# Another order of ranking, row additions and digit copies in a block of expert retrieval

### Which function is being tuned?

```python
q = (xn @ w_q.T).reshape(b, n, 2, h, kd).transpose(2, 0, 1, 3, 4)
sim = jnp.einsum('pbnhd,hkpd->pbnhk', q, keys)
s, i = jax.lax.top_k(sim, k)                     # 8 best of 64 keys, for each of two halves
all_scores = (sx[..., :, None] + sy[..., None, :]).reshape(b, n, h, k * k)
all_idx = (ix[..., :, None] * nk + iy[..., None, :]).reshape(b, n, h, k * k)
scores, pk = jax.lax.top_k(all_scores, k)        # 8 best of 64 pairs
idx = jnp.take_along_axis(all_idx, pk, axis=-1)
w_down = key_in[idx]
w_up = key_out[idx]
o = jnp.einsum('bnd,bnhkd->bnhk', inputs, w_down)
o = jax.nn.gelu(o, approximate=False) * jax.nn.softmax(scores, axis=-1)
return jnp.einsum('bnhk,bnhkd->bnd', o, w_up)
```

### What was edited?

VectorE now ranks a tile's keys and pairs together (`select`). After the second tile's gate it ranks the next block's first tile, adds the rows of the present first tile, ranks the next block's second tile, settles the next block's first tile, and adds the present second tile's rows. `coords`, `delta` and `expo` exist twice, and `upper` gets a buffer of its own. GpSimd places the picks of both tiles of the next block in one turn, and ScalarE takes both exponentials of the next block at the end of a turn. TensorE transposes the first tile's picks after three groups of `down` instead of eight, the second tile's right after the first tile's weights, ahead of the next scores; the next block's second scores come after a quarter of the second `up` instead of half. ScalarE copies the picks' digits (`uv`) from the transposed tile; VectorE keeps the copies of the shares (`part`).

```diff
-        coords = sb("b_coords", [P, 2, PICKS], U32)
+        coords = [sb(f"b_coords{t}", [P, 2, PICKS], U32) for t in range(2)]
-        delta = sb("b_delta", [P, H, TOP])
-        expo = sb("b_expo", [P, H, TOP])
+        delta = [sb(f"b_delta{t}", [P, H, TOP]) for t in range(2)]
+        expo = [sb(f"b_expo{t}", [P, H, TOP]) for t in range(2)]
-        upper = coords[:, 0, :].bitcast(F32)
+        upper = sb("b_upper", [P, PICKS])
...
# GpSimd
-                place_picks(j, 1, chain)
                 if more:
                     split_low(j + 1)
-                if more:
                     place_picks(j + 1, 0, chain)
+                    place_picks(j + 1, 1, chain)
...
# TensorE
             def turn_picks(j, t):
                 pe.wait_ge(cat_ready.sem, cat_ready.at(j, t + 1))
+                pe.wait_ge(uv_ready.sem, uv_ready.at(j, t + 1 - 1))
...
             def turn(i, more):
-                down(i, range(0, NV // 4))
+                down(i, range(0, 3))
                 turn_picks(i, 0)
-                down(i, range(NV // 4, NV // 2))
+                down(i, range(3, NV // 2))
                 weights(i, 0)
+                turn_picks(i, 1)
                 if more:
                     scores(i + 1, 0)
-                turn_picks(i, 1)
                 up(i, 0, range(0, 3 * NV // 4))
                 weights(i, 1)
                 up(i, 0, range(3 * NV // 4, NV))
-                up(i, 1, range(0, NV // 2))
+                up(i, 1, range(0, NV // 4))
                 if more:
                     scores(i + 1, 1)
-                up(i, 1, range(NV // 2, NV))
+                up(i, 1, range(NV // 4, NV))
...
# ScalarE
+            def take_places(j, t):
+
+                act.wait_ge(tr_done.sem, tr_done.at(j, t + 1))
+                for r in range(2):
+                    on = slice(64 * r, 64 * r + 64)
+                    turned = tr_b[on, 0:2 * P].rearrange("p (a n r) -> p a r n", a=2, r=2)[:, :, r, :]
+                    last = act.activation(uv[on, :, :, :], turned.unsqueeze(3).to_broadcast([64, 2, PICKS, 4]), ACT.Copy)
+                last.then_inc(uv_ready.sem, 1)
+
             def turn(j, more):
-                gelus(j, range(0, NV // 4))
+                gelus(j, range(0, 3))
+                take_places(j, 0)
+                gelus(j, range(3, NV // 4))
                 if more:
                     normalise(j + 1)
                 gelus(j, range(NV // 4, NV // 2))
-                exps(j, 1)
+                take_places(j, 1)
                 if more:
                     split_high(j + 1)
-                if more:
                     exps(j + 1, 0)
+                    exps(j + 1, 1)
 
             normalise(0)
             split_high(0)
             exps(0, 0)
+            exps(0, 1)
...
# VectorE, take_picks
-                dve.wait_ge(tr_done.sem, tr_done.at(j, t + 1))
+                dve.wait_ge(uv_ready.sem, uv_ready.at(j, t + 1))
...
-                    dve.tensor_copy(uv[on, :, :, :], turned[:, 0:2, :, :])
                     last = dve.tensor_copy(part[on, 0, :, :], turned[:, 2, :, :])
...
# VectorE
             def turn(i, more, chain):
-                settle(i, 0, chain)
-                rank_pairs(i, 1, chain)
                 take_picks(i, 0, chain)
                 chain.wait()
                 one_hots(i, 0, chain)
+                settle(i, 1, chain)
                 gate(i, 0)
-                settle(i, 1, chain)
                 take_picks(i, 1, chain)
                 chain.wait()
                 one_hots(i, 1, chain)
                 gate(i, 1)
+                if more:
+                    select(i + 1, 0, chain)
                 add_rows(i, 0)
                 if more:
-                    rank_keys(i + 1, 0, chain)
-                    rank_pairs(i + 1, 0, chain)
-                    rank_keys(i + 1, 1, chain)
+                    select(i + 1, 1, chain)
+                    settle(i + 1, 0, chain)
                 add_rows(i, 1)
 
+            def select(j, t, chain):
+                rank_keys(j, t, chain)
+                rank_pairs(j, t, chain)
+
             first = Chain(dve, dve_own.sem)
-            rank_keys(0, 0, first)
-            rank_pairs(0, 0, first)
-            rank_keys(0, 1, first)
+            select(0, 0, first)
+            select(0, 1, first)
+            settle(0, 0, first)
```

More of the change, by code:

```diff
@@ L561, in retrieve_experts @@
         picks_read = sig("b_picks_read", 4, 2)
-        cat_ready, tr_done = sig("b_cat", 2), sig("b_tr", 2)
+        cat_ready, tr_done = sig("b_cat", 2, 2), sig("b_tr", 2)
+        uv_ready = sig("b_uv", 2, 1)
         gen_ready, w_done = sig("b_gen", 4, 1), sig("b_w", 2 * GROUPS, GROUPS)
@@ L567, in retrieve_experts @@
         rows_in, kept = sig("b_rows_in", 16), sig("b_kept", 32, 32)
-        DVE_FIRST, DVE_TURN = 5, 24
+        DVE_FIRST, DVE_TURN = 12, 24
         POOL_TILE = 5
@@ L610, in _ @@
             pool.wait_ge(consts.sem, 2)
-            for s in (xn_ready, xl_ready, sims_done, topk_read, picks_read, gen_ready, w_done, h_done, gelu_done, x2_done,
+            for s in (xn_ready, xl_ready, sims_done, topk_read, picks_read, cat_ready, uv_ready, gen_ready, w_done, h_done, gelu_done, x2_done,
                       kept):
@@ L622, in place_picks @@
                 wait_apart(pool, topk_done.sem, topk_done.at(j, t + 1), passed.sem)
-                pool.tensor_copy(coords_f[:, :, :], coords[:, :, :]).then_inc(picks_read.sem, 1)
+                wait_apart(pool, cat_ready.sem, cat_ready.at(j, t), passed.sem)
+                pool.tensor_copy(coords_f[:, :, :], coords[t][:, :, :]).then_inc(picks_read.sem, 1)
                 pool.tensor_copy(at_f[:, :, :, :], best_at[:, :, :, :]).then_inc(picks_read.sem, 1)
@@ L644, in turn @@
             def turn(j, more):
-                chain = Chain(pool, pool_own.sem, j * (2 * POOL_TILE) + POOL_TILE)
-                place_picks(j, 1, chain)
+                chain = Chain(pool, pool_own.sem, (j + 1) * (2 * POOL_TILE))
                 if more:
                     split_low(j + 1)
-                if more:
                     place_picks(j + 1, 0, chain)
-                assert chain.n == (2 * POOL_TILE if more else POOL_TILE), chain.n
+                    place_picks(j + 1, 1, chain)
+                assert chain.n == (2 * POOL_TILE if more else 0), chain.n
             split_low(0)
-            place_picks(0, 0, Chain(pool, pool_own.sem))
+            first = Chain(pool, pool_own.sem)
+            place_picks(0, 0, first)
+            place_picks(0, 1, first)
             with pool.Fori(0, BLOCKS - 1) as i:
@@ L799, in exps @@
                 act.wait_ge(topk_done.sem, topk_done.at(j, t + 1))
-                act.activation(expo[:, :, :], delta[:, :, :], ACT.Exp).then_inc(exp_done.sem, 1)
+                act.wait_ge(cat_ready.sem, cat_ready.at(j, t + 1 - 2))
+                act.activation(expo[t][:, :, :], delta[t][:, :, :], ACT.Exp).then_inc(exp_done.sem, 1)
             def gelus(j, groups):
@@ L866, in rank_pairs @@
                 chain.link(last)
-                dve.tensor_tensor(delta[:, :, :], top[:, :, :], top[:, :, 0:1].to_broadcast([P, H, TOP]), ALU.subtract)
+                dve.tensor_tensor(delta[t][:, :, :], top[:, :, :], top[:, :, 0:1].to_broadcast([P, H, TOP]), ALU.subtract)
                 chain.wait()
                 flat = top_at[:, :, :].rearrange("p h k -> p (h k)")
-                dve.tensor_scalar(coords[:, 0, :], flat, 3, None, ALU.logical_shift_right)
-                dve.tensor_scalar(coords[:, 1, :], flat, 7, None, ALU.bitwise_and).then_inc(topk_done.sem, 1)
+                dve.tensor_scalar(coords[t][:, 0, :], flat, 3, None, ALU.logical_shift_right)
+                dve.tensor_scalar(coords[t][:, 1, :], flat, 7, None, ALU.bitwise_and).then_inc(topk_done.sem, 1)
             def settle(j, t, chain):
@@ L878, in settle @@
                 dve.wait_ge(exp_done.sem, exp_done.at(j, t + 1))
-                chain.link(dve.reduce_sum(total[:, :], expo[:, :, :], axis=AXX))
+                chain.link(dve.reduce_sum(total[:, :], expo[t][:, :, :], axis=AXX))
                 chain.wait()
@@ L889, in settle @@
                 for k in range(2):
-                    last = dve.scalar_tensor_tensor(cat[:, 2, k, :].rearrange("p (h k) -> p h k", h=H), expo[:, :, :], SHARE_SCALE,
+                    last = dve.scalar_tensor_tensor(cat[:, 2, k, :].rearrange("p (h k) -> p h k", h=H), expo[t][:, :, :], SHARE_SCALE,
                                                     share[:, :].unsqueeze(2).to_broadcast([P, H, TOP]), ALU.mult, ALU.mult)
```

### What did one profiled run look like?

How to read it: one execution, slowest core, us unless ns; L and a number is a source line. 1 busy time by engine, 2 the same in 40 slices (tenths; PEclk the granted TensorE clock), 3 DMA queues, 4 the chain that set the end, 5 groups by cost and what they waited for, 6 DMA issues and landing times. The chain is left out here.

```text
span 2332.7 us, 42050 instructions
## 1 busy us (share of the span) xinstructions
PE 2080.3 (89%) x14854; PEld 1731.0 (74%) x14854; DVE 1752.0 (75%) x5180; ACT 749.6 (32%) x1431; POOL 429.0 (18%) x438
## 2 busy tenths in 40 slices
PE   5658999999999999999999996899899899889987
PEld 4447788888888889888888885666676666767675
DVE  5755887798788888888889885586685858676684
ACT  4434022112211222012211220454554545454452
POOL 4323133212331133113311331100000000000000
PEclk9877999999999999999999998999999999999999
DMA  5450000000000000000000001000000000000000
GB/s 162 165 180 12 8 7 13 13 7 7 13 13 9 8 10 13 13 7 7 13 13 7 7 10 64 18 2 27 0 27 0 27 16 11 27 0 27 0 19 10
DMA packets 51147, 57.97 MB, mean 25 GB/s; under 512 B 4001, under 2 KB 46241, under 8 KB 51105
## 3 DMA queue, kind: packets, MB, share of 16 engines
q1 hardware_dynamic: 48928, 53.23, 7.1%
q10 hardware_dynamic: 2176, 4.19, 0.5%
HBM read 40.64 MB, written 16.78 MB: 25 GB/s over the span
## 5 line engine op out<-in xcount | busy, mean ns | idle before, releaser
L740 PE MATMUL b_bank<-key_up,key_rows 128*128 128x256 f32 x2048 | 452.4, 380 | 0.0
L740 PEld LDWEIGHTS b_bank<-key_up,key_rows 128*128 128x128 f32 x2048 | 388.1, 191 | 58.0 <-issue 7.2
L731 PE MATMUL b_bank<-b_weigh_v,b_hot_u 128*128 128x64 f16 x4096 | 250.5, 252 | 53.3 <-DVE key_rows L944 51.0
L56 PE MATMUL b_bank<-b_x_hi,b_key_lo 128*128 128x256 f32 x1024 | 290.7, 284 | 0.0
L731 PEld LDWEIGHTS b_bank<-b_weigh_v,b_hot_u 128*128 128x128 f16 x4096 | 241.9, 127 | 61.0 <-DVE b_weigh_v L933 58.0
L57 PE MATMUL b_bank<-b_x_lo,b_key_hi 128*128 128x256 f32 x1024 | 285.9, 279 | 0.0
L58 PE MATMUL b_bank<-b_x_hi,b_key_hi 128*128 128x256 f32 x1024 | 285.5, 279 | 0.0
L805 ACT ACTIVATE key_rows<-b_bank 128x512 f32<-128x512 f32 x256 | 153.3, 599 | 289.6 <-PE b_bank L58 289.6
L1450 ACT ACTIVATE c_probs<-c_score,c_nmax 128x576 f32<-128x576 f32 x256 | 189.0, 740 | 175.4 <-DVE c_nmax L1562 171.1
L800 ACT ACTIVATE b_expo<-b_delta 128x64 f32<-128x64 f32 x32 | 8.2, 257 | 670.9 <-DVE b_coords L871 670.8
L1562 DVE TENSOR_REDUCE c_nmax<-c_score 128x1 f32<-128x576 f32 x256 | 188.0, 753 | 24.5 <-PE c_score L58 24.0
(11 more groups left out here) (220 smaller groups left out, 3759.6 us busy)
## 6 DMA issues: line engine op xcount, KB each, us to landing
a_xa<-in_x_dram SPq DMA_DIRECT2D x8, 512.0 KB, 3.5
a_xr<-in_x_dram SPq DMA_DIRECT2D x8, 512.0 KB, 4.8
key_rows<-in_L_ffn_key_in_dram SPq DMA_DIRECT2D x8, 512.0 KB, 4.8
key_up<-in_L_ffn_key_out_dram SPq DMA_DIRECT2D x8, 512.0 KB, 5.8
x_rows<-a_x SPq DMA_DIRECT2D x8, 512.0 KB, 3.5
x_norm_t<-a_xt ACTq DMA_DIRECT2D x8, 512.0 KB, 2.8
b_x_raw<-x_norm_t SPq DMA_DIRECT2D x16, 256.0 KB, 2.7
b_x_rows<-x_rows SPq DMA_DIRECT2D x16, 256.0 KB, 2.6
```

Source lines behind the costliest of these rows:

```text
L56: pe.matmul(out, w_lo, x_hi, start=start, stop=False)
L731: last = pe.matmul(o, hot_u[h][:, m, :], weigh_v[h][:, m, k, :, :], start=(k == 0), stop=(k == 1))
L740: last = pe.matmul(up_b[t][:, 0:D], gated[:, v, t * P:(t + 1) * P], key_up[:, v, :], start=(v == 0), stop=(v == NV - 1))
```

### How long did it take before?

| what | value |
|---|---|
| median of 3 runs | 2332.49 us (2332.08 to 2333.42) |
| the profiled execution's own time | 2334.46 us |
| its span in the trace | 2332.7 us |
| busy PE, DVE, ACT, POOL | 2080.3, 1752.0, 749.6, 429.0 us |
| idle before L731 PE MATMUL (weights), all blocks | 53.3 us, of which 51.0 us released with DVE key_rows L944 |
| mean granted TensorE clock | 0.971 of full speed |

### What happened to the run time?

Change in run time: -2.7%.

The changed kernel takes 2270.41 us (median of 4 runs, 2269.93 to 2270.77) against 2332.95 us before: ratio 0.9732, 95% interval 0.9715 to 0.9748. The span of the profiled execution fell from 2332.7 to 2268.6 us, by 64.1 us.

What follows compares the result with a forecast made beforehand. The prediction took TensorE to set the retrieval's pace, waiting for VectorE's one-hots and picks. From 61 us of waits it took 4 us of new waits and 9 us in the first block: 48 us gained, 2284 us, range 2270 to 2306.

Steps and rivals of the forecast that it cites:

- the one-hots would be ready some 4 us before the weights want them: VectorE's new order in a retrieval block: both halves of each tile's one-hots end some 4 us before TensorE's weight products.
- 61 us of waits: TensorE's waits for VectorE in the retrieval's 16 blocks: 53 us for one-hot weights, about 8 us for transposes; nearly all goes.
- 4 us of new waits: Small new waits in the retrieval after the reordering, perhaps 4 us, taken off the gain.
- 9 us in the first block: First block: ScalarE waits for both rankings before its first gelu, so TensorE stops after two groups, about 9 us lost.
- the 48 us: Predicted net gain for the whole kernel: 61 - 4 - 9 = 48 us.
- The digit copies: Copies of the picks' digits, 0.68 us each, two a tile, leave VectorE; ScalarE has room for them between gelus.
- The waits for the weights: TensorE's waits before the second half of each tile's weight products, 2.36 and 0.88 us a block, 53 us over 16 blocks.
- The transposes' wait: TensorE's transposes wait about half a microsecond more for their concatenated picks, about 8 us over 16 blocks.
- The strongest way to slower: ScalarE's wait for the second ranking recurs every block: 16 stops of about 7 us, 112 us, giving 2383 us; slower 0.07.

### Why was the prediction right, and where its sum was off?

**The main cause.** TensorE sets the pace of the retrieval, and VectorE made it wait twice in every block for the one-hot weights. Undisturbed, the second 64 of a tile's weight products start 3.56 us after the first; before the change they started 6.10 to 6.24 us after in the first tile of a steady block and 4.61 us after in the second. The change removed both waits, and a block went from 76.17 to 71.93 us. That was the forecast: with both tiles ranked under the end of the block before and the first transpose earlier, the one-hots would be ready some 4 us before the weights want them. In one block of the changed kernel the two halves are ready 7.7 and 5.9 us before in the first tile, 5.1 and 3.2 us before in the second. The direction and range (2270 to 2306 us) held. The sum did not: it took 61 us of waits, less 4 us of new waits and 9 us in the first block, and the 48 us came out as 62.5. So the time, 2270.4 us, lies only 0.4 us inside the low end of the range, and that it lies inside is luck, as a term of 13 us was left out (below).

**What in the change did it.** The forecast treated the change as one. The runs take it apart:

| what differs from the kernel before | us | us a block |
|---|---|---|
| nothing | 2332.95 | 76.17 |
| first transpose after 5 groups, not 8 | 2292.48 | 73.43 |
| new ranking order with its buffers and the earlier second scores | 2310.89 | 74.27 |
| both transposes and second settling forward, old ranking order | 2317.37 | 75.19 |
| all but the early first transpose | 2319.29 | 75.15 |
| all but the second tile's settling and transpose forward | 2293.78 | 73.16 |
| all but the digit copies on ScalarE | 2272.45 | 71.93 |
| all | 2270.41 | 71.93 |

The kernel before took 2330.9 to 2333.0 us (medians) beside these runs.

Moving the first transpose, one number, is worth 40 us alone: VectorE had stood idle 3.2 to 3.4 us in each steady block for that transpose, and was then 2.4 to 2.5 us late. The other 22 us need two things together. Settling the second tile ahead of the first tile's gate removes the second tile's wait, but it puts 2.5 us in front of the gate; TensorE has four weight banks and then waits. Only with the new ranking order and with the early transpose is there room: without the new order TensorE waited 2.65 us before the second half, without the early transpose 2.16 us. The new order takes the pair ranking (4 us) from the head of the block, and with it GpSimd's placing of the second tile's picks, beside which the one-hots took 3.5 us longer; which of the two makes the room no run parts.

**The digit copies.** The forecast counted their leaving VectorE as part of the relief. It is worth nothing here: with the copies back on VectorE a block takes 71.93 us, the same. VectorE had to wait for ScalarE's two copies (1.18 us) in the place where it had made its own (2 x 0.6 us), so the chain did not get shorter.

**The term left out: TensorE's clock.** The forecast priced the waits and nothing behind them. In the kernel before, in 5 of the 14 steady blocks, the 64 products behind a wait of 2.5 us took 5.36 us instead of 3.73. Timeline and then windows of one of them (columns of the windows: us, busy of PE, PEld, DVE, ACT, POOL with counts, granted clock, DMA share, GB/s):
```profile
631.23 5.36 PE L731 MATMUL b_bank<-b_weigh_v,b_hot_u 128*128 128x64 f16 x64 [2.50 <-DVE key_rows L944]
```
```profile
631.20:632.50 1.30, 1.27 (x22) 1.30 (x23) 1.30 (x3) 0.00 (x0) 0.00 (x0) 0.91 0.00 0
632.50:634.00 1.50, 1.50 (x17) 1.50 (x16) 1.06 (x3) 0.00 (x0) 0.00 (x0) 0.50 0.00 0
634.00:636.60 2.60, 2.60 (x32) 2.60 (x31) 1.29 (x2) 0.00 (x0) 0.00 (x0) 0.67 0.00 0
636.60:640.00 3.40, 3.40 (x9) 1.44 (x9) 3.01 (x9) 0.00 (x0) 0.00 (x0) 1.00 0.00 0
```
The granted clock fell to 0.50, the lower level of 1.2 GHz, about a microsecond after the products had started again, and came back to 1.00, 2.4 GHz; each time cost 1.63 us (5.36 - 3.73). The Trainium skill, "TensorE: Matmul & The Clock Gate", Part 1, names two states of the gate, half rate and full rate; the 0.50 and 1.00 of these rows agree, the values between are stretches that hold some of each. Five such blocks make 8.2 us, the two slow halves of the first block 3.3 us, and a slower stretch of row products in the last block (11.86 us for 48 products instead of 10.5) 1.3 us: some 13 us that went with the waits. This is most of the 14.5 us between the forecast sum and the measured one; the other terms were off both ways and nearly cancel.

**The smaller terms.** The waits for the weights were priced at 53 us by idle time. By starts they cost more, since the modelled ends hide part of a gap: 2.55 and 1.05 us in a block where the idle times are 2.36 and 0.88, and some 59 us over all blocks. The transposes' wait of half a microsecond a block, 8 us, was oversized: the weight loads waited, but TensorE's products were still running, and it cost about 0.1 us a block; in the last block, without scores to cover it, it was 3.17 us, so some 5 us in all. The small new waits, put at 4 us, were under 1 us. With the clock's 13 us and the first block (next paragraph), the terms as measured are 59 + 5 + 13 - 1 - 11 = 65 us, beside the 64.1 us by which the profiled execution became shorter.

**The first block.** The forecast had ScalarE stop TensorE there for about 9 us, because both rankings now come ahead of the first gelu. The stop is 10.1 us, and the clock is at its lower level behind it (0.51 granted from 230.0 to 233.5 us), which costs about 1.2 us more. Timeline of the changed kernel, ScalarE and TensorE:
```profile
228.17 0.26 ACT L805 ACTIVATE b_expo<-b_delta 128x64 f32<-128x64 f32 x1 [12.76 <-DVE b_coords L888]
228.44 1.28 ACT L810 ACT_TABLE_LOAD   x1
...
230.39 0.58 PE L56 MATMUL b_bank<-b_x_hi,b_key_lo 128*128 128x256 f32 x1 [10.12 <-ACT key_rows L810]
```
The block became only 2.6 us longer, because its own waits and slow halves went too. The strongest way to slower, that this stop recurs in every block, did not come: in a steady block the second ranking ends at 732.3 us, where the next downward products begin at 732.4, and ScalarE, ready for its first gelu, still waits 0.24 us for TensorE's products.

**Left open.** The five falls come in every third block, 228.7 us apart. Why there, and not in other blocks with the same 2.50 us wait, the traces don't tell.

### What carries over to other kernels?

When the limiting engine waits for a second engine, look at what that second engine waited for shortly before: here it stood idle for a transpose that the limiting engine could have done earlier, and moving it was worth two thirds of the whole change. Shift work off the second engine only where the receiver does not stand in the same chain, and bring work forward past a consumer only when the room for it has been made first; here the early transpose alone gave 40 us, and with two more things brought forward beside it only about 14. A wait on TensorE can cost more than its length, as the products behind it may run at the lower clock.

### What did the runs show of the hardware?

Waits of 2.4 to 2.5 us were followed by the lower clock in 5 of 14 steady blocks, and one such fall cost 1.6 us more, two thirds of the wait itself; behind waits of 0.9 us in the second tile no slow half was seen in the kernel before. The length of the wait alone does not decide: with waits of 2.1 to 2.2 us (the changed kernel with the late transpose) the clock fell in 2 of 14 steady blocks, with waits of 2.6 to 2.8 us (transposes and settling forward, old ranking order) in 3 of 14.

With the new ranking order alone the first tile's wait fell by 1.4 us with the same start of VectorE's copies. In the kernel before, four products of a weight half took 3.68 us while GpSimd placed the second tile's picks; with the new order alone, where GpSimd was idle at that point, they took 2.59 us. Timelines of VectorE, before and with the new ranking order alone:
```profile
773.11 3.68 DVE L933 TENSOR_TENSOR b_weigh_v<-b_hot_v,b_part 64x1024 f16<-64x1024 f16 x4
```
```profile
766.81 2.59 DVE L937 TENSOR_TENSOR b_weigh_v<-b_hot_v,b_part 64x1024 f16<-64x1024 f16 x4
```
The Trainium skill, "SBUF — State Buffer", section "Who interferes with whom", says that a VectorE instruction with two SBUF inputs contends with a GpSimd instruction that reads SBUF. These products have two SBUF inputs, and the two times agree with it. So do the eight traces together, which hold 64 such groups of four each: the 357 groups with no GpSimd instruction beside them took 2.58 to 2.59 us; of the 155 others, 127 took 3.56 to 4.99 us, and the 28 beside which GpSimd began only in their last 0.2 us took 2.58 to 2.59 us. In the kernel before this made the first tile's one-hots 2.2 us later in a block, nearly as much as TensorE waited for them; by this reckoning it is a part of the cause of that wait, which the forecast did not count, but no run changed GpSimd's work alone.
